# One spreading product a group, stores in channel halves, and no join between images in an adaptive high-pass filter

## The diff under test

The coefficients are stored in another order of planes: each image row has its three filter rows turned by the row's number modulo 3, so that one matrix, chosen by the strip, spreads all ten rows of a group. `spread` issues one product in place of three. The store of a chunk of coefficients is cut by rows into five sets, each in one or two transfers. The join (a wait for all stores of the image and a one-column product that ScalarE waited for) is gone; ScalarE waits at the first strips of an image for the store and the carry of the buffer it fills. A strip's store is two transfers of 128 channels: the first is issued at the strip's end, the second after the first carry of the next strip.

```diff
-CARRIES = 2 * (STRIPS - 1) + 1
+CARRIES = 2 * (STRIPS - 1)
+STORE_PARTS = 2
+WHOLE_ROWS = P // K * K
+COEF_ROWS = [slice(a, WHOLE_ROWS, K) for a in range(K)] + [slice(a, a + 1, 1) for a in range(WHOLE_ROWS, P)]
...
-                    spread[part * KK + (r - phase + 2) % K * K + s % K, phase, r * IC + s] = 1
+                    spread[(r + turn + 1) % K * KK + part * K + s % K, turn, r * IC + s] = 1
...
-    def store_rows(queue, img, m, j):
+    def store_rows(queue, img, m, j, c):
...
-        dst = bass.AP(out.tensor, at, [[H * W, P], [P * H * W, CH], [1, (hi - lo) * W]])
+        dst = bass.AP(out.tensor, at, [[H * W, P], [1, (hi - lo) * W]])
...
 def spread(img, m, j, t):
-            for phase in range(K):
-
-                rows = len(range(phase, OR, K))
-                src = bass.AP(kw[j % KW_BUFS], phase * KW_PITCH + t * GROUP_COLS,
-                              [[OR * KW_PITCH, P], [ZC, len(blocks)], [K * KW_PITCH, rows], [1, cols]])
-                dst = bass.AP(o, phase * ZC, [[512, P], [OR * ZC, len(blocks)], [K * ZC, rows], [1, cols]])
-                last = nc.tensor.matmul(dst, spread_sb[:, phase, :], src,
-                                        start=True, stop=True, skip_group_check=True)
+            src = bass.AP(kw[j % KW_BUFS], t * GROUP_COLS,
+                          [[OR * KW_PITCH, P], [ZC, len(blocks)], [KW_PITCH, OR], [1, cols]])
+            dst = bass.AP(o, 0, [[512, P], [OR * ZC, len(blocks)], [ZC, OR], [1, cols]])
+            last = nc.tensor.matmul(dst, spread_sb[:, j * SR % K, :], src,
+                                    start=True, stop=True, skip_group_check=True)
...
 def collect(img, m, j, t):
-            if t == 0 and not (in_first(m) and j < OUT_BUFS):
-                act.wait_ge(stored[buf], 16 * (...))
-            if is_first(m, j):
-                if t == 0:
-                    act.wait_ge(carried, CARRIES_BEFORE + img * CARRIES)
-            elif not (in_first(m) and j < OUT_BUFS) and t in (0, HALF_GROUPS):
+            reused = img > 0 or not in_first(m) or j >= OUT_BUFS
+            if t == 0 and reused:
+                act.wait_ge(stored[buf], STORE_PARTS * 16 * (...))
+            if reused and t in (0, HALF_GROUPS):
...
+                elif j == (STRIPS - 2) % OUT_BUFS:
+                    act.wait_ge(carried, CARRIES_BEFORE + (img - 1) * CARRIES + (2 * (STRIPS - 2) + part + 1))
...
 def chunk(...):
-            nc.gpsimd.dma_start(
-                coefs[bass.ds(img, 1)].rearrange("n q h w -> h (n q) w")[ht * P:(ht + 1) * P, :, w0:w0 + cols],
-                pieces[:, :, 0:cols]).then_inc(coefs_stored, 16)
-            yield
+            for rows in COEF_ROWS:
+                turn = (ht * P + rows.start) % K
...
+                for i, end, to in ((0, K - turn, turn), (K - turn, K, 0)):
+                    if i < end:
+                        nc.gpsimd.dma_start(dst[:, to * KK:(to + end - i) * KK], mine[:, i * KK:end * KK])\
+                            .then_inc(coefs_stored, 16)
+                yield
...
 def blend(img, steps):
-            store_rows(nc.gpsimd, img, 0, 0)
+            store_rows(nc.gpsimd, img, 0, 0, 0)
             for s in range(1, STRIPS):
                 carry_rows(img, s, 0)
+                store_rows(nc.gpsimd, img, *divmod(s - 1, LOOP_STRIPS), 1)
                 next(steps, None)
                 next(steps, None)
                 carry_rows(img, s, 1)
                 pool.wait_ge(carried, CARRIES_BEFORE + img * CARRIES + 2 * s)
-                store_rows(nc.gpsimd, img, *divmod(s, LOOP_STRIPS))
+                store_rows(nc.gpsimd, img, *divmod(s, LOOP_STRIPS), 0)
                 next(steps, None)
+            store_rows(nc.gpsimd, img, *divmod(STRIPS - 1, LOOP_STRIPS), 1)
             for _ in steps:
                 pass
-
-            for b in range(OUT_BUFS):
-                pool.wait_ge(stored[b], 16 * STORES_OF[b] * (img + 1))
-            nc.gpsimd.tensor_tensor(spare[:], spare[:], numbers[:, 0:1], ALU.mult).then_inc(carried, 1)
```

More of the change, by code:

```diff
@@ L88 @@
 CHUNKS = (H // P) * len(CHUNK_COLS)
+WHOLE_ROWS = P // K * K
+COEF_ROWS = [slice(a, WHOLE_ROWS, K) for a in range(K)] + [slice(a, a + 1, 1) for a in range(WHOLE_ROWS, P)]
+COEF_STORES = [sum(1 + (0 < (ht * P + rows.start) % K) for rows in COEF_ROWS) for ht in range(H // P)]
 assert STRIPS == TILES and STRIPS % SLOTS == 0 and QROWS * IC == Q and 0 < LAST_COLS <= ZC
@@ L104, in constants @@
         for s in range(IC):
-            for phase in range(K):
+            for turn in range(K):
                 for part in range(PARTS):
-                    spread[part * KK + (r - phase + 2) % K * K + s % K, phase, r * IC + s] = 1
+                    spread[(r + turn + 1) % K * KK + part * K + s % K, turn, r * IC + s] = 1
             for y in range(OR):
@@ L166, in build @@
     primer = sb("primer", [P, 32])
-    spare = sb("spare", [P, 1])
     at = 0
@@ L232, in group, with coef_stores @@
         return img * IMAGE_GROUPS + s * GROUPS + t
+    def coef_stores(chunks):
+        return sum(COEF_STORES[n % CHUNKS // len(CHUNK_COLS)] for n in range(chunks))
     def cols_of(t):
@@ L293, in in_first @@
         return isinstance(m, int) and m == 0
-    def store_rows(queue, img, m, j):
+    def store_rows(queue, img, m, j, c):
         lo = 1 if is_first(m, j) else 0
         hi = SR + 1 if is_last(m, j) else SR
-        at = img * (C * H * W) + m * (LOOP_STRIPS * SR * W) + (j * SR - 1 + lo) * W
-        dst = bass.AP(out.tensor, at, [[H * W, P], [P * H * W, CH], [1, (hi - lo) * W]])
-        queue.dma_start(dst, out_rows[j % OUT_BUFS][:, :, lo:hi, :].rearrange("p c y w -> p c (y w)"))\
+        at = (img * C + c * P) * (H * W) + m * (LOOP_STRIPS * SR * W) + (j * SR - 1 + lo) * W
+        dst = bass.AP(out.tensor, at, [[H * W, P], [1, (hi - lo) * W]])
+        queue.dma_start(dst, out_rows[j % OUT_BUFS][:, c, lo:hi, :].rearrange("p y w -> p (y w)"))\
             .then_inc(stored[j % OUT_BUFS], 16)
@@ L337, in first_kw @@
             if j == 0:
-                sp.wait_ge(coefs_stored, 16 * CHUNKS * (img + 1))
+                sp.wait_ge(coefs_stored, 16 * coef_stores(CHUNKS * (img + 1)))
                 sp.wait_ge(cleared, 1)
@@ L602, in collect @@
             buf = j % OUT_BUFS
-            if t == 0 and not (in_first(m) and j < OUT_BUFS):
-                act.wait_ge(stored[buf], 16 * (img * STORES_OF[buf] + m * (LOOP_STRIPS // OUT_BUFS) + j // OUT_BUFS))
-            if is_first(m, j):
-                if t == 0:
-                    act.wait_ge(carried, CARRIES_BEFORE + img * CARRIES)
-            elif not (in_first(m) and j < OUT_BUFS) and t in (0, HALF_GROUPS):
+            reused = img > 0 or not in_first(m) or j >= OUT_BUFS
+            if t == 0 and reused:
+                act.wait_ge(stored[buf], STORE_PARTS * 16 * (img * STORES_OF[buf] + m * (LOOP_STRIPS // OUT_BUFS) + j // OUT_BUFS))
+            if reused and t in (0, HALF_GROUPS):
                 part = int(t > 0)
-                act.wait_ge(carried, CARRIES_BEFORE + img * CARRIES + m * (2 * LOOP_STRIPS) + (2 * (j - OUT_BUFS) + part + 1))
+                if not in_first(m) or j >= OUT_BUFS:
+                    act.wait_ge(carried, CARRIES_BEFORE + img * CARRIES + m * (2 * LOOP_STRIPS) + (2 * (j - OUT_BUFS) + part + 1))
+                elif j == (STRIPS - 2) % OUT_BUFS:
+                    act.wait_ge(carried, CARRIES_BEFORE + (img - 1) * CARRIES + (2 * (STRIPS - 2) + part + 1))
             for c in range(CH):
@@ L905, in chunk @@
             if n:
[L906 to L909, removed]
+                pool.wait_ge(coefs_stored, 16 * coef_stores(n))
+            high, mid, low = (pieces.rearrange("p (i part j) w -> p part i j w", i=K, part=PARTS)[:, part, :, :, 0:cols]
+                              for part in range(PARTS))
+            nothing = number("0", cols).unsqueeze(1).unsqueeze(2).to_broadcast((P, K, K, cols))
+            whole_coef = coef[:, :, 0:cols].rearrange("p (i j) w -> p i j w", i=K)
+            rest = weighed[:, :, 0:cols].rearrange("p (i j) w -> p i j w", i=K)
             step(nc.gpsimd.tensor_tensor(high, whole_coef, nothing, ALU.add))
@@ L919, in chunk @@
             assert done == STEPS_A_CHUNK, done
-            nc.gpsimd.dma_start(
-                coefs[bass.ds(img, 1)].rearrange("n q h w -> h (n q) w")[ht * P:(ht + 1) * P, :, w0:w0 + cols],
-                pieces[:, :, 0:cols]).then_inc(coefs_stored, 16)
-            yield
+            for rows in COEF_ROWS:
+                turn = (ht * P + rows.start) % K
+                mine = pieces[rows, :, 0:cols]
+                dst = coefs[bass.ds(img, 1)].rearrange("n q h w -> (n h) q w")[
+                    ht * P + rows.start:ht * P + rows.stop:rows.step, :, w0:w0 + cols]
+                for i, end, to in ((0, K - turn, turn), (K - turn, K, 0)):
[3 more added lines that the diff above has]
+                yield
         def carry_rows(img, s, part):
@@ L958, in _ @@
         pool.wait_ge(const_in, 32)
```

(3 more changed lines are left out.)

## The program it belongs to

```python
compressed = einsum('bchw,oc->bohw', x, w_comp)                 # 256 -> 64 channels
logits = conv3x3_same(compressed, w_gen) + b_gen                # 64 -> 9 planes
kw = softmax(logits, axis=1).reshape(B, H, W, 3, 3) * hamming2d
kw = kw / (kw.sum(axis=(-1, -2), keepdims=True) + 1e-8)
xp = pad(x, 1, mode='reflect')
agg = sum(xp[:, :, i:i+H, j:j+W] * kw[:, i*3+j][:, None] for i in range(3) for j in range(3))
return x + (x - agg)
```

## Where the time went without the edit

| what | value |
|---|---|
| time, median of 3 runs | 2421.74 us (2418.47 to 2422.53) |
| profiled execution, its own time | 2424.92 us |
| its span in the profile | 2423.1 us |
| TensorE busy | 2232.9 us (92%) |
| VectorE, ScalarE, GpSimd busy | 62%, 41%, 52% |
| DMA, mean over the span | 355 GB/s |
| TensorE idle before the spreading product (L496), until coefficients had landed | 84.5 us, 43 times, longest 5.8 us |
| TensorE idle before the blending product (L511), until ScalarE had copied | 46.5 us, 10 times, longest 11.1 us |
| ScalarE idle before L613, until the join's product (L950) | 30.9 us, 2 times |
| ScalarE idle before L613, until a store had landed | 37.5 us, 8 times |
| a store of a strip, 2048 KB, issue to landing | 14.3 us (median of 120) |

### Profiler output for the unedited kernel

How to read it: one execution, slowest core, us unless ns; L and a number is a source line. 1 busy time by engine, 2 the same in 40 slices (tenths; PEclk the granted TensorE clock), 3 DMA queues, 4 the chain that set the end, 5 groups by cost and what they waited for, 6 DMA issues and landing times. The chain is left out here.

```text
span 2423.1 us, 50555 instructions
## 1 busy us (share of the span) xinstructions
PE 2232.9 (92%) x16832; PEld 1804.3 (74%) x16832; DVE 1493.4 (62%) x2651; ACT 1002.2 (41%) x2145; POOL 1253.5 (52%) x1133
## 2 busy tenths in 40 slices
PE   8999999999898889899989888879988897998997
PEld 4555555555798889745579888879988887998987
DVE  1334355343887677525388667767876775876876
ACT  1222222222354455422245444545544553554554
POOL 1000699969398622279029849425987721322322
PEclk9999999999899999999999999999999998999999
DMA  9999999999999999999989999998999998999996
GB/s 388 356 344 343 364 365 375 359 375 346 246 392 374 333 385 360 394 382 357 341 260 391 371 323 369 388 371 296 363 397 337 355 361 287 383 371 372 365 367 277
DMA packets 235541, 859.39 MB, mean 355 GB/s; under 512 B 20416, under 2 KB 29632, under 8 KB 170816
## 3 DMA queue, kind: packets, MB, share of 16 engines
q1 hardware_dynamic: 114112, 420.88, 48.6%
q0 software_dynamic: 40832, 292.04, 30.8%
q10 hardware_dynamic: 80384, 143.68, 18.5%
HBM read 564.49 MB, written 292.03 MB: 353 GB/s over the span
## 5 line engine op out<-in xcount | busy, mean ns | idle before, releaser
L511 PE MATMUL bank<-band,shared 128*128 128x140 f32 x9728 | 1375.9, 293 | 52.2 <-ACT out_rows L613 46.5
L511 PEld LDWEIGHTS bank<-band,shared 128*128 128x128 f32 x9728 | 1252.4, 195 | 58.8 <-ACT out_rows L613 26.5
L613 ACT COPY out_rows<-bank 128x420 f32<-128x420 f32 (+1 forms) x1792 | 806.9, 466 | 771.3 <-PE bank L511 584.8
L762 DVE STREAM_TRANSPOSE shared<-x_rows 128x768 f32<-128x768 f32 (+1 forms) x896 | 795.5, 888 | 0.2 <-issue 0.2
L749 DVE TENSOR_TENSOR band<-bank,const_sb 128x420 f32<-128x420 f32 x768 | 443.0, 577 | 380.8 <-PE bank L496 367.2
L931 POOL TENSOR_TENSOR out_rows<-out_rows 128x504 f32<-128x504 f32 x248 | 316.5, 1277 | 582.2 <-ACT out_rows L613 574.6
L404 PE MATMUL bank<-x_rows,comp_sb 128*64 128x512 f32 x2048 | 499.7, 609 | 13.2 <-DMA x_rows<-x 12.7
L496 PE MATMUL bank<-kw_strip,spread_sb 128*128 128x126 bf16 (+3 forms) x2688 | 310.0, 223 | 101.6 <-DMA kw_strip<-coefs 84.5
L569 ACT COPY shared<-bank 128x512 f32<-128x512 f32 x256 | 149.5, 585 | 598.5 <-PE bank L404 580.7
L870 POOL TENSOR_TENSOR norm<-norm,const_sb 128x16 f32<-128x16 f32 (+3 forms) x128 | 373.1, 2915 | 7.4
L418 PEld LDWEIGHTS bank<-gen_sb,shared 128*128 128x128 f32 x2048 | 250.2, 191 | 165.1 <-issue 145.4
(11 more groups left out here) (49 smaller groups left out, 795.1 us busy)
## 6 DMA issues: line engine op xcount, KB each, us to landing
x_rows<-x SPq DMA_DIRECT2D x256, 1024.0 KB, 8.0
out<-out_rows POOLq DMA_DIRECT2D x120, 2048.0 KB, 14.3
x_rows<-x SPq DMA_DIRECT2D x256, 512.0 KB, 16.8
x_rows<-x ACTq DMA_DIRECT2D x256, 512.0 KB, 14.1
kw_strip<-coefs SPq DMA_DIRECT2D x120, 80.0 KB
planes<-map_rows ACTq DMA_DIRECT2D x96, 96.0 KB, 6.6
out<-out_rows POOLq DMA_DIRECT2D x4, 2304.0 KB, 13.4
out<-out_rows POOLq DMA_DIRECT2D x4, 1792.0 KB, 14.2
```

Source lines behind the costliest of these rows:

```text
L511: last = nc.tensor.matmul(o[:, :, b * ZC:b * ZC + cols], turned[r][:, b, c * P:(c + 1) * P], band[r][:, b, :, 0:cols], start=True, stop=Tr ...
L613: nc.scalar.copy(out_rows[buf][:, c, :, t * GROUP_COLS:t * GROUP_COLS + cols], blend_ps[(2 * (j * GROUPS + t) + c) % OUT_BANKS][:, 0:OR * ...
L762: nc.vector.transpose(turned[(j * GROUPS + t) % RING][:, 0:n].rearrange("p b c -> p (b c)"), bass.AP(x_rows[j % SLOTS], PAD + t * GROUP_CO ...
```

## Timing with the edit

New time over old: 0.9849, so faster.

The changed kernel took 2384.93 us (median of 4 runs, 2381.82 to 2390.27), the kernel before beside it 2422.14 us (2418.47 to 2426.1): ratio 0.9849, 95% interval 0.9829 to 0.9869, 37 us less. Its profiled execution took 2381.82 us, with a span of 2380.0 us.

The account below looks back on a forecast made before the run. The prediction took TensorE as nearly the bound in the blends, with the transfers close behind. From 2421.7 us it took 20 for the join and 27 for the spreading, 0 for the stores: 2375 us, range 2338 to 2412.

Parts of the forecast that it names:

- TensorE is nearly the bound, the transfers close behind: In the blends: TensorE busy 312.23 of 330 us in the last, all 50 us of its best stretch at 394 GB/s.
- The spreading product: 0.09 us a group, 81 us in all, a third let through, 27 us: Spreading in the blends: two fewer products save 0.09 us for each of 896 groups; full DMA engines pass a third, 27 us.
- The join: 10 us at each of two places, 20 us: Between successive last three blends: removing the stop returns 8 us, plus about 2 us of slow clock, at each of two joins.
- about 3 us of stop: At an image's first strip: waiting for the store of the last strip but one still stops TensorE for about 3 us.
- Stores in halves: 0 us: On GpSimd: half stores and coefficient pieces add some 240 issues of about 0.7 us, mostly in idle time, 0 us.
- the collision of the later half: Output stores: buffers return half a strip later, stores hit loads; waits grow 70 us, gains 35 us, about 2457 us; slower 0.08.
- the slow way: Later half store delays buffers and collides with loads: coefficient and store waits grow 70 us, about 2457 us; slower 0.08.
- Coefficient stores in pieces: 0 us: On GpSimd: coefficient stores in up to eight pieces, within some 240 more issues with the halves, mostly in idle time, 0 us.

## Review

### Why the prediction held in its total and missed in its parts

**The outcome and its cause.** Forecast were 2375 us (2338 to 2412), faster with a chance of 0.86; measured were 2384.9 us, 37 us faster (ratio 0.985). The gain comes from all three parts: taken out of the changed kernel one at a time, the later half store cost 18 us, the single product 13 us and the missing join 12 us. By the medians they help each other: each alone in the kernel before gained just 0.27 to 0.41%, 0.83 to 0.96% in all, and the three together 1.5%. The reading that fits is that over more than a few strips the blends go at the pace of the transfers and not of TensorE. At full pace the changed TensorE asks for 4.33 MB every 10.19 us, 425 GB/s; 398 GB/s flowed in its best 51 us, and over the last blend 354, with the DMA engines busy 99% of it. Time saved on one side only mostly comes back as a wait on the other. The largest part by the medians, though not beyond the intervals, was the one that the forecast had priced at zero.

**"TensorE is nearly the bound, the transfers close behind."** This was read from a stretch of 50 us in which TensorE was busy throughout and 394 GB/s flowed, and from TensorE's 312 busy us of 330 in the last blend. Both are right, and the order is wrong. By this arithmetic that stretch was paid for with loads made ahead: three products at full pace, 10.59 us a strip, already need 409 GB/s. In the same blend of the kernel before, 85 us without idle time at 389 GB/s were followed by 99 us with TensorE idle for 11 us. With one product alone in that kernel, seven strips ran at the new pace with 391 GB/s, and then came 117 us with TensorE idle for 17 us.

**The spreading product: 0.09 us a group, 81 us in all, a third let through, 27 us.** Both factors were off. The price of a product was taken from the durations of three long and three short products (0.36 and 0.22 us). The short ones were misread as 64, 48 and 48 columns: the row shows 16 (`128x16`), and they are 16, 12 and 12. Read rightly, the same working gives about 0.14 us a group, 122 us in all, which is further off, because products overlap their neighbours and durations do not add up to time. Start to start, a full group went from 1.68 to 1.625 us and a strip from 10.59 to 10.19 us: 51 us for 128 strips. Of these, 13 us counted when three products were put back into the changed kernel, 7 and 10 us when one product was made alone on two chips. That the full DMA engines would not let it all through was right; it was about a quarter or less of a smaller sum. With one product alone TensorE's busy time in the blends fell by 32 and 36 us on those two chips and not by 51, as the granted clock was 0.962 in place of 0.969, and its idle time there grew by 22 and 16 us: a slower clock took a share of the saving that the forecast had not counted.

**The join: 10 us at each of two places, 20 us.** The mechanism was right as to the place: the ways from an image's last store to the next one's first fell from 24.4 and 24.2 us to 18.0 and 16.2 us, 14.4 us in all. ScalarE then waited 4.96 and 5.77 us there for the store of the last strip but one. TensorE, for which about 3 us of stop were forecast, did not wait for that at either place, but 3.84 and 2.40 us for coefficients a strip later. The step that failed is to book the rest of the stop as gain. With the join taken away alone the ways shrank by 16.7 us and 7 us were left of it; in the profiled execution the last blend grew from 357 to 369 us and its waits for coefficients from 13.0 to 22.7 us. In the changed kernel, the join put back cost 12 us. Beside one or both of the other parts its removal was worth 0.35 to 0.67%, alone 0.28%; why is not shown.

**Stores in halves: 0 us, with the collision of the later half as the way to slower.** This missed by the most. The buffers do come back later: ScalarE's waits for stores rose from 37.5 to 91.6 us, as the slow way had it. The coefficients came earlier, though: 73.2 us of TensorE's waits with the later half, 94.2 us with both halves issued at the strip's end, 108.5 us with whole stores. With whole stores the changed kernel took 2401.1 us, with both halves at the end 2402.7 us, and inside the blends (from the first to the last store issue of each image) both stood at 1495 us against 1464 us. So it is the delay that gains, not the split: a strip's end then puts 1 MB of writes beside the 2 MB of loads and the coefficients, and not 2 MB. The forecast saw this meeting of stores and loads only as a loss. Less writing beside the loads does not explain it alone, though. In the first three blends, each with a refinement of coefficients beside it, the waits for coefficients fell from 83 us with whole stores to 42 us with the later half; in the last blend, with the same stores and loads but no refinement, they were 24.9 and 25.3 us. Why the delay helps stays open.

The Trainium skill, "DMA: Bandwidth & Descriptors", section "Queues, rings and completion order", says that each DMA engine takes turns, packet by packet, between the queues it has work for. By that rule a store in progress takes its share from the loads beside it; the waits for coefficients of 108.5, 94.2 and 73.2 us fit this over the whole kernel, those of the last blend do not, and no run here shows the turns themselves.

**Coefficient stores in pieces: 0 us.** Their 128 issues took 91.6 us of GpSimd; what that cost the kernel was not measured by itself.

**Why the total held.** 20 and 27 us were forecast for two parts that give 13 to 17 us together when each is done alone, and nothing for the one whose removal costs 18 us. The missed terms offset each other, which is luck.

**Open.** The gain inside the blends lies in the first three, which took about 13 us less each; in the last, the only one with no refinement of coefficients beside it, the kernel before with the later half alone took 357.1 us against 356.7 us without, and the whole change 363.0 and 356.3 us in two executions against 360.1 us with whole stores. Whether the later half helps because the refinement's own transfers share GpSimd's queue with the stores was not tried.

### What to carry to other kernels

Before pricing saved engine time, multiply the bytes of one step by the new pace and compare with the rate of the best stretch: if the demand (425 GB/s here) is above what flowed (398), a busy engine may only be living on loads made ahead, and most of the saving can return as waits and a lower clock, as it did here. A large store that is issued together with the next loads can be worth splitting in time, even if the buffers come back later: it was worth 18 us here, in the blends that had a refinement's own transfers beside them. Look then at when the small load lands that everything waits for. Take a part's price from start-to-start times, and ask of each removed stop what was catching up during it.

### What the runs showed of the hardware

With a mix of loads and stores from one core, 398 GB/s flowed over 51 us and 400 GB/s over 40.7 us (both halves at the strip's end), with the DMA engines full. These are peaks: 50 us of the changed kernel's last blend that begin 9 us before its best 51, with TensorE just as busy, had 382 GB/s, and its whole blends 354 to 374. The Trainium skill, "DMA: Bandwidth & Descriptors", section "Bandwidth", gives about 358 GB/s for a core whose neighbour streams as well and, for large loads, up to 425 GB/s for a lone core; in these stretches this lone core lies between the two.

One product of 420 bfloat16 columns costs about a fifth less than three of 168, 126 and 126. Where ScalarE drains blending products with no spread between them it copies every 0.715 us, thus 1.43 us for a group's two halves; a group took 1.68 us with three spreads and 1.625 us with one, so three cost about 0.25 us and one about 0.195 us.
